# A macaron block of mixture-of-experts FFNs and attention: one pass picks the rows of two tiles and gathers 21, high parts come straight from x, rows are numbered by partition, and steps change places

## The chip, the cores and the metric

The kernel runs on one NeuronCore of a Trainium2 chip. The metric is the device time of one execution in microseconds. A core has five engines with a queue of instructions each: TensorE (PE, with its weight loads as PEld), VectorE (DVE), ScalarE (ACT), GpSimd (POOL) and SyncE (SP), which only starts transfers. They run side by side and meet at semaphores.

## The reference

Input x has 4 x 512 tokens of 128 numbers; all of it is fp32.

```python
x = x + 0.5 * ffn(layernorm(x))
x = x + attention(layernorm(x))
x = x + 0.5 * ffn(layernorm(x))

def ffn(x):                            # E = 8 experts, 128 -> 512 -> 128
    probs = softmax(x @ gate_w.T)
    top_w, sel = top_k(probs, 2)       # two experts for each token
    top_w = top_w / sum(top_w)
    h = gelu(x @ W1[e] + b1[e])        # exact gelu; needed for the chosen e alone
    y = h @ W2[e] + b2[e]
    out = sum over the chosen e of top_w[e] * y[e]
    return out + gelu(x @ sW1 + sb1) @ sW2 + sb2   # a shared expert for every token

def attention(x):                      # 8 heads of 16, 2 KV heads, batch of 4 sequences
    q, k, v = x @ Wq.T + bq, x @ Wk.T + bk, x @ Wv.T + bv
    scores = q . k / sqrt(16), causal, the 32 latest keys only
    m = max(scores.max(), sink_bias)
    attn = exp(scores - m) / (sum(exp(scores - m)) + exp(sink_bias - m))
    return (attn @ v) @ Wo.T + bo
```

## The kernel before

The two FFNs are one program that runs four passes, numbered ph 0 to 3. A pass is one FFN on one half of the tokens (1024, two blocks of 512): ph 0 and 1 are the first FFN, ph 2 and 3 the second. The attention of the two sequences of a half stands between its first and its second FFN. x stays in SBUF, as token t * 128 + p on partition p.

**A pass.** The normalised rows xn are split into a 16-bit high part (`pre_hi`, ScalarE) and a low part (`pre_lo`, VectorE), which stand side by side in xs; SP stores them to DRAM as xr. TensorE turns the high and low parts (key `tr`, L700) and forms the logits (`logits`). VectorE picks the two experts of a token, ranks it among those of the same expert (`pos` on TensorE counts over partitions, L748 and L751), and computes its slot (`place`). The 2048 slots and their padding are cut into 23 tiles of 128 that belong to one expert each. TensorE turns the slot table into lists of rows (`idx`, L762): from_row, the token of each slot, and to_row, where its result goes. These are the tiles' two sources: the first `PICKED[ph]` tiles are picked, that is, multiplied by one-hot matrices from xs in SBUF (`pick`, 16 products, L712, the one-hot from VectorE L1247, the eviction `pevict` on ScalarE L986); the others are gathered from xr by an indirect DMA of POOL (L531) and turned in pairs (`xtr`, four transposes, L727; `xevict`, L994). A pick needs no list of rows and can start before `idx`.

**A tile.** 12 first products with high and low parts (L617 to L619), four gelus on ScalarE (L926), eight fp32 second products (L653) and a bias product (L656), the eviction (L939), and a scatter by POOL to yd in DRAM (`give_back`, L539). The shared expert's units (first products L688 to L690, second L668 and L673, gelu L931) are put between the tiles; VectorE adds their result to x (`add_shared`, L1174). When the tiles of a pass are done SP brings yd back in two halves (`load_y`, L473, into the buffer stage), and VectorE adds the two weighted results of a token to x (`comb`, 16 operations for each of two halves, L1299). Then the norm of the next layer starts: VectorE's statistics, GpSimd's power (rstd, L520), VectorE's nmr (L1148), ScalarE's xn (L963).

**What sets the order.** The units of the four passes have a step each, in all 124: 0 to 29 for the first pass, 31 to 34 shared, 35 to 57 the tiles of pass 1, 62 to 84 those of pass 2, 93 to 115 those of pass 3, shared units between and behind. All that is not a unit has a place in a table of its engine (`PE_AT`, `ACT_AT`, `DVE_AT`, `POOL_AT`, `SP_AT`). A place n.006 to n.4 comes behind the first products of step n, n.5 and more behind the second products of the unit two steps before (LAG). So a place orders an engine's own instructions; it gives no time. TensorE's results of all extra steps go to a ring m of four PSUM banks in the order of PE_AT: the k-th waits till the (k-4)-th has been read. POOL starts the first eight gathers of a pass at step ROWS_FROM, and each later one when one of the eight buffers xg is free, in the order of the tiles; scatters come three steps after their tile's step.

## Time and profile before

| | us |
|---|---|
| median of 3 runs | 347.33 |
| lowest to highest | 346.01 to 348.64 |
| the profiled execution | 346.32 |
| its span | 344.6 |
| PE busy | 303.0 (88%) |
| ACT busy | 236.3 (69%) |
| DVE busy | 192.8 (56%) |
| POOL busy | 183.9 (53%) |

The span goes from the first to the last recorded instruction; 1.7 us of the execution's time lie around it. The granted clock of TensorE is a mean 0.994 of full speed. A matrix product shows its own length though the next has begun, so that a run of n products takes less than n times the length of one. In the timeline a row is the start, the length, the engine, the line, the operation and what it writes and reads; x48 is a row of 48 like instructions in a row, and a bracket is the idle time ahead of it and what ended it.

### The profile page before, as it was taken

The page shows a single profiled execution, that of the slowest core. Times are in us where ns is not written, and L with a number is a line of the kernel's source. Part 1 is how long each engine was busy: PE and PEld are TensorE (multiplying, and loading weights), DVE is VectorE, ACT ScalarE, POOL GpSimd, SP SyncE. Part 2 cuts the span into 40 slices and gives each one's busy share as a digit, 9 for nine tenths or more (in the row PEclk, how much of TensorE's full clock was granted, in tenths as well). Part 3 has the DMA queues.
Part 4 walks back from the last instruction along what each step waited for, and adds up shares of the span by engine and source line. Part 5 has one row for each costly group of instructions (what it writes and reads, how often), then busy time and mean ns, then how long its engine had stood idle before and what let it go on. Part 6 is the DMA issues. An engine that isn't in the chain of part 4 may idle for free.

```text
span 344.6 us, 11433 instructions
## 1 busy us (share of the span) xinstructions
PE 303.0 (88%) x3899; PEld 272.8 (79%) x3907; DVE 192.8 (56%) x662; ACT 236.3 (69%) x677; POOL 183.9 (53%) x199
## 2 busy tenths in 40 slices
PE   0596899999998987999988997969998799999995
PEld 0365799999987766899877885959987699998874
DVE  6999630059554579555699428884647992000006
ACT  4992468878468966969743897779684337787741
POOL 6200477777478587044524878861253057577720
PEclk9999999999999999999999999999999989999999
DMA  7594475654464244132237453342014527456133
GB/s 218 214 286 119 170 236 180 202 147 153 138 220 158 79 150 123 40 94 79 63 142 244 163 180 131 90 93 85 11 61 119 182 82 248 158 183 193 61 101 105
DMA packets 38521, 49.11 MB, mean 143 GB/s; under 512 B 5451, under 2 KB 22944, under 8 KB 38466
## 3 DMA queue, kind: packets, MB, share of 16 engines
q1 hardware_dynamic: 33192, 37.73, 32.2%
q0 software_dynamic: 5184, 10.63, 12.4%
q8 instruction: 34, 0.56, 0.7%
q14 instruction: 21, 0.17, 0.2%
q10 hardware_dynamic: 90, 0.03, 0.0%
HBM read 14.88 MB, written 9.18 MB: 70 GB/s over the span
## 4 chain that ended last, share of the span: by engine, by line
PE 46%; DVE 23%; issue 10%; ACT 10%; DMA 6%; POOL 4%; SPq 1%; ACTq 0%; DVEq 0%
PE y L653 15%; PE z L617 4%; DVE stage L1339 4%; PE m L848 4%; PE z L619 4%; PE z L618 3%; DMA xg<-xr,from_row 3%; ACT h L926 3%; PE m L712 3%; POOL xg L531 3%; PE y L668 3%; ACT xn L963 2%; PE m L836 2%; DMA x<-in_L_attn_x_dram 2%; DVE w L1319 1%
## 5 line engine op out<-in xcount | busy, mean ns | idle before, releaser
L926 ACT ACTIVATE h<-z,w_tile 128x128 f32<-128x128 f32 x368 | 105.4, 376 | 33.5 <-PE z L619 32.8
L539 POOL DMA_INDIRECT yd<-ysb,to_row x92 | 91.5, 995 | 62.0 <-ACT ysb L939 42.0
L531 POOL DMA_INDIRECT xg<-xr,from_row x70 | 70.3, 1005 | 73.7 <-issue 46.5
L653 PE MATMUL y<-w,h 128*128 x736 | 102.0, 281 | 0.3 <-ACT ysb L939 0.3
L653 PEld LDWEIGHTS y<-w,h 128*128 128x128 f32 x736 | 90.1, 192 | 2.1 <-issue 0.5
L617 PE MATMUL z<-xgt,w_tile 128*128 128x128 f16 x368 | 66.8, 220 | 7.3 <-issue 3.3
L619 PE MATMUL z<-xgt,w_tile 128*128 128x128 f16 x368 | 66.9, 220 | 0.0
L618 PE MATMUL z<-xgt,w_tile 128*128 128x128 f16 x368 | 66.8, 220 | 0.0
L617 PEld LDWEIGHTS z<-xgt,w_tile 128*128 128x128 f16 x368 | 36.1, 98 | 14.1 <-issue 10.3
L618 PEld LDWEIGHTS z<-xgt,w_tile 128*128 128x128 f16 x368 | 36.1, 98 | 0.3
L619 PEld LDWEIGHTS z<-xgt,w_tile 128*128 128x128 f16 x368 | 36.1, 98 | 0.0
L668 PEld LDWEIGHTS y<-w,h 128*128 128x128 f32 x256 | 33.4, 196 | 3.1 <-issue 0.3
L1174 DVE SCALAR_TENSOR_TENSOR x<-y,x 128x512 f32<-128x512 f32 x8 | 5.5, 687 | 52.4 <-PE y L673 52.1
L668 PE MATMUL y<-w,h 128*128 128x128 f32 x256 | 34.7, 281 | 0.0
L931 ACT ACTIVATE h<-z,sb 128x512 f32<-128x512 f32 x32 | 21.7, 685 | 14.9 <-PE z L690 14.9
L939 ACT ACTIVATE ysb<-y 128x128 f32<-128x128 f32 x92 | 26.5, 288 | 6.7 <-PE y L656 5.8
L712 PE MATMUL m<-onehot,xs 128*128 128x128 f16 x352 | 22.6, 219 | 4.3 <-DVE onehot L1247 4.3
L994 ACT ACTIVATE xgt<-m 128x512 f16<-128x512 f16 (+1 forms) x37 | 21.1, 583 | 7.3 <-PE m L727 6.3
L712 PEld LDWEIGHTS m<-onehot,xs 128*128 128x128 f16 x352 | 20.3, 98 | 6.0 <-issue 5.7
L986 ACT ACTIVATE xgt<-m 128x256 f16<-128x256 f32 x22 | 8.5, 384 | 21.2 <-PE m L712 20.5
L1165 DVE COPY xt<-m 128x256 f16<-128x256 f16 x32 | 7.1, 282 | 28.2 <-PE m L700 28.2
L963 ACT ACTIVATE xn<-x,nmr,rstd 128x128 f32<-128x128 f32 x48 | 19.8, 491 | 3.9 <-POOL rstd L520 2.7
(206 smaller groups left out, 542.6 us busy)
## 6 DMA issues: line engine op xcount, KB each, us to landing
w_tile<-w SPq DMA_DIRECT2D x92, 258.0 KB
stage<-yd SPq DMA_DIRECT2D x8, 512.0 KB, 4.6
stage<-in_L_ffn_W_dram SPq DMA_DIRECT2D x8, 256.0 KB, 6.3
xr<-xs SPq DMA_DIRECT2D x8, 256.0 KB, 2.4
w<-in_L_ffn_W_dram SPq DMA_DIRECT2D x8, 256.0 KB, 4.7
yd<-ysb,to_row POOLq DMA_INDIRECT x92
xg<-xr,from_row POOLq DMA_INDIRECT x70
x<-in_L_attn_x_dram SPq DMA_DIRECT2D x4, 256.0 KB, 4.6
```

The lines of the kernel that those rows point to most:

```text
L531: pool.indirect_dma_start(out=xg[:, g % XR, :], out_offset=None, in_=xr[ph], in_offset=bass.IndirectOffsetOnAxis(ap=from_row[:, ph, i:i + ...
L539: pool.indirect_dma_start(out=yd[ph], out_offset=bass.IndirectOffsetOnAxis(ap=to_row[:, ph, i:i + 1], axis=0), in_=ysb[:, r % YR, :], in_o ...
L617: pe.matmul(part, w[:, c, :], hi, start=(c == 0), stop=False, skip_group_check=True)
L618: pe.matmul(part, w[:, c, :], lo, start=False, stop=False, skip_group_check=True)
L619: op = pe.matmul(part, w[:, FC + c, :], hi, start=False, stop=True, skip_group_check=True)
L653: pe.matmul(to, h32[:, u % HB, c * P:(c + 1) * P], w2[:, bass.ds(e, 1), c, :].rearrange("p a d -> p (a d)"), start=(c == 0), stop=False, s ...
L668: op = pe.matmul(to[:, t * D:(t + 1) * D], h32[:, u % HB, t * P:(t + 1) * P], w2[:, SHARED, c, :], start=(c == 0 and t == 0), stop=False, ...
L712: op = pe.matmul(bank(k)[:, part * P:(part + 1) * P], xs[ph % 2][:, t, part * D:(part + 1) * D], onehot[:, o % OR, t, :], start=(t == 0 an ...
L926: op = act.activation(h32[:, u % HB, cols], z[:, u % 2, cols], ACT.Gelu, bias=bias[:, c:c + 1], scale=1 / WS)
L931: act.activation(h32[:, u % HB, :], z[:, u % 2, :], ACT.Gelu, bias=sb1[:, c:c + 1], scale=1 / WS)\
L939: act.activation(ysb[:, r % YR, :], y[:, Y_USE[u] % 2, 0:D], ACT.Copy).then_inc(y_used[Y_USE[u] % 2], 1)
L963: op = act.activation(xn[:, s, t, :], x[:, T + t, :], ACT.Identity, bias=nmr[:, s, t:t + 1], scale=rstd[:, s, t:t + 1])
```

## The change

1. `PICKED` goes from [6, 4, 4, 8] to [6, 2, 4, 8]: pass 1 picks two tiles, not four, and gathers 21, not 19. Two one-hots, 32 products and two evictions go, two gathers, one turn of a pair and its eviction come.
2. In passes 2 and 3 ScalarE writes the high parts straight from x (`pre_hi_of_x`), in four operations with the norm's scale and bias, where it wrote xn in 32 bits and then copied it to 16. VectorE makes the 32-bit rows (`rows_normed_32`, four operations just behind nmr) and subtracts as before.
3. `place` splits a slot into its tile and its lane by adding and taking away a large number, in three operations, not four.
4. The rows of yd are numbered so that the results of a partition's tokens stand side by side: `load_y` reads, for each half, one run of 4 KB for each partition, where it read four of 1 KB. GpSimd's table of the row numbers follows.
5. Places moved, below in the diff. Pass 1 makes its list of rows at step 29, not 33. `comb(2, 0)` goes ahead of the row numbers of pass 3.

```diff
-PICKED = [6, 4, 4, 8]
+PICKED = [6, 2, 4, 8]
...
 PE_AT = {
-    ('tr', 1, 0): 23.006, ('tr', 1, 3): 24.506, ('logits', 1): 25.006, ('pos', 1): 27.1538,
+    ('tr', 1, 0): 20.006, ('tr', 1, 3): 21.506, ('logits', 1): 22.006, ('pos', 1): 24.1538,
-    ('pick', 1, 0): 33.506, ('pick', 1, 1): 33.507, ('pick', 1, 2): 33.508, ('idx', 1): 33.509, ('pick', 1, 3): 33.51,
+    ('idx', 1): 29.506, ('pick', 1, 0): 33.506, ('pick', 1, 1): 33.507, ('xtr', 1, 1): 35.006,
-    ('turn_w',): 35.60047, ('xtr', 1, 2): 36.506, ('xtr', 1, 3): 37.506, ('xtr', 1, 4): 38.506,
+    ('turn_w',): 36.10047, ('xtr', 1, 2): 37.006, ('xtr', 1, 3): 37.506, ('xtr', 1, 4): 39.006,
-    ('v', 1): 43.508, ('qk', 1): 43.509,
+    ('qk', 1): 43.509, ('v', 1): 43.51,
-    ('logits', 2): 56.506,
+    ('logits', 2): 56.24508,
-    ('xtr', 2, 9): 77.006, ('scores', 3, 0): 77.007,
+    ('scores', 3, 0): 76.68095, ('xtr', 2, 9): 77.006,
-    ('tr', 3, 2): 86.004, ('tr', 3, 3): 86.00467, ('logits', 3): 86.67067, ('pos', 3): 88.004,
+    ('tr', 3, 2): 85.504, ('tr', 3, 3): 85.50467, ('logits', 3): 86.17067, ('pos', 3): 87.504,
-    ('xtr', 3, 9): 110.506,
+    ('xtr', 3, 9): 108.49707,
...
 ACT_AT = {
-    ('tanh', 1): 27.506, ('xn', 7): 84.006, ('xevict', 3, 9): 110.006, ('xevict', 3, 10): 112.006,
+    ('tanh', 1): 24.506, ('xn', 7): 83.68165, ('xevict', 3, 9): 107.99707, ('xevict', 3, 10): 111.27684,
...
 DVE_AT = {
-    ('wo',): 5.005, ('masks',): 9.006, ('comb', 2, 0): 91.0005,
+    ('wo',): 0.011, ('masks',): 7.79903, ('comb', 2, 0): 89.09955,
...
-    ('att_pow', 0): 34,
+    ('att_pow', 0): 36,
-    ('load_y', 0): 37.72666, ('load_y', 3): 123,
+    ('load_y', 0): 36.7, ('load_y', 3): 123.30307,
...
-                                 yd[ph][rows].rearrange("(t p k) d -> p t k d", p=P, k=2)).then_inc(yc_loaded[j], 16)
+                                 yd[ph][rows].rearrange("(p t k) d -> p t k d", p=P, k=2)).then_inc(yc_loaded[j], 16)
...
+            def pre_hi_of_x(g):
+
+                n = norm_no("pre", g)
+                ph, j = g // 2, g % 2
+                s, T = n % NR, TT * (g % NBLK)
+                act.wait_ge(n_rstd, n + 1)
+                act.wait_ge(n_nmr, n + 1)
+                act.wait_ge(rows_stored[ph - 2], 32)
+                act.wait_ge(m_ready, USE[("pick", ph - 2, PICKED[ph - 2] - 1)] + 1)
+                for t in range(TT):
+                    op = act.activation(xs[ph % 2][:, TT * j + t, 0:D], x[:, T + t, :], ACT.Identity,
+                                        bias=nmr[:, s, t:t + 1], scale=rstd[:, s, t:t + 1])
+                op.then_inc(n_xn, 1)
...
                     if name == "xn":
-                        normalized("pre", *arg)
-                        pre_hi(*arg)
+                        pre_hi_of_x(*arg)
...
+            def rows_normed_32(b):
+                n = norm_no("pre", b)
+                s = n % NR
...
+                dve.wait_ge(n_nmr, n + 1)
+                x_settled(b % NBLK)
+                for t in range(TT):
+                    op = dve.tensor_scalar(xn[:, s, t, :], x[:, TT * (b % NBLK) + t, :], rstd[:, s, t:t + 1],
+                                           nmr[:, s, t:t + 1], ALU.mult, ALU.add)
+                op.then_inc(rows_normed, 1)
...
-                dve.wait_ge(pre_hi_done, g + 1)
+                if g < NBLK:
+                    dve.wait_ge(pre_hi_done, g + 1)
+                else:
+                    dve.wait_ge(n_xn, n + 1)
+                    dve.wait_ge(rows_normed, g - NBLK + 1)
...
-                chained(dve.tensor_copy(sloti[:, :], slot32[:, :]), ph)
-                chained(dve.tensor_scalar(lanei[:, :], sloti[:, :], P - 1, None, ALU.bitwise_and), ph)
-                chained(dve.tensor_copy(lane[:, :], lanei[:, :]), ph)
-                chained(dve.tensor_tensor(start[:, :], slot32[:, :], lane[:, :], ALU.subtract), ph)
+                chained(dve.tensor_scalar(start[:, :], slot32[:, :], 0.5 - P / 2, TO_128, ALU.add, ALU.add), ph)
+                chained(dve.tensor_scalar(start[:, :], start[:, :], -TO_128, None, ALU.add), ph)
+                chained(dve.tensor_tensor(lane[:, :], slot32[:, :], start[:, :], ALU.subtract), ph)
```

The order of three places follows, before and then changed. The rows give a line, an operation, what it writes and reads and its size; the lines of the changed kernel are one to thirty higher.

GpSimd, from the last scatters of pass 0 to the second rstd of the first attention. yd<-ysb is a scatter, xg<-xr a gather, rstd a norm's power. Before:

```order
L539 DMA yd<-ysb,to_row 4992x128 x11
L531 DMA xg<-xr,from_row 128x256 x8
L520 TENSOR_TENSOR rstd<-ve,half 128x4
L539 DMA yd<-ysb,to_row 4992x128 x2
L531 DMA xg<-xr,from_row 128x256
L520 TENSOR_TENSOR rstd<-ve,half 128x4
```

Changed:

```order
L540 DMA yd<-ysb,to_row 4992x128 x11
L532 DMA xg<-xr,from_row 128x256 x8
L521 TENSOR_TENSOR rstd<-ve,half 128x4
L532 DMA xg<-xr,from_row 128x256
L540 DMA yd<-ysb,to_row 4992x128
L532 DMA xg<-xr,from_row 128x256
L540 DMA yd<-ysb,to_row 4992x128
L532 DMA xg<-xr,from_row 128x256
L521 TENSOR_TENSOR rstd<-ve,half 128x4
```

Between the two powers there are five indirect DMAs in place of three.

TensorE around step 77, where the third block's scores stand (m<-win,identb puts the mask into a bank, m<-k_hi,stage are the scores, m<-ident,xg the turn of a pair). Before:

```order
L656 MATMUL y<-wb,ones 128x128
L609 TENSOR_LOAD te
L609 ISA x2
L617 MATMUL z<-xgt,w_tile 128x128
...
L619 MATMUL z<-xgt,w_tile 128x128
L727 MATMUL m<-ident,xg 128x128 x4
L816 MATMUL m<-win,identb 128x512 x2
L688 MATMUL m<-k_hi,stage 128x64
```

Changed:

```order
L654 ISA
L654 MATMUL y<-w,h 128x128
L657 ISA
L657 MATMUL y<-wb,ones 128x128
L817 MATMUL m<-win,identb 128x512 x2
L689 MATMUL m<-k_hi,stage 128x64
L690 MATMUL m<-k_lo,stage 128x64
```

The twelve first products of step 77 and the four transposes behind them now come after the scores.

VectorE at the end of pass 3's router (told is the table that goes into idx, from_row and to_row the lists, x<-stage one combine operation of comb(2, 0)). Before:

```order
L1263 CAST told<-at_tile 128x16x23
L1247 TENSOR_TENSOR onehot<-coln,key 128x1024 x2
L1277 SCALAR_TENSOR_TENSOR padded<-m,pad 128x23
L1279 CAST from_row<-m 128x23
L1280 TENSOR_TENSOR to_row<-m,padded 128x23
L1174 SCALAR_TENSOR_TENSOR x<-y,x 128x512
L1299 SCALAR_TENSOR_TENSOR x<-stage,s_gate,x 128x128 x8
```

Changed:

```order
L1292 CAST told<-at_tile 128x16x23
L1276 TENSOR_TENSOR onehot<-coln,key 128x1024 x2
L1328 SCALAR_TENSOR_TENSOR x<-stage,s_gate,x 128x128 x8
L1306 SCALAR_TENSOR_TENSOR padded<-m,pad 128x23
L1308 CAST from_row<-m 128x23
L1309 TENSOR_TENSOR to_row<-m,padded 128x23
L1204 SCALAR_TENSOR_TENSOR x<-y,x 128x512
```

Eight combine operations have come ahead of the three operations that make the lists.

## Rows read from the trace of the kernel before

**Rows 1.** The page, parts 1 and 4: busy time, and the chain by engine

```profile
PE 303.0 (88%) x3899; PEld 272.8 (79%) x3907; DVE 192.8 (56%) x662; ACT 236.3 (69%) x677; POOL 183.9 (53%) x199
...
PE 46%; DVE 23%; issue 10%; ACT 10%; DMA 6%; POOL 4%; SPq 1%; ACTq 0%; DVEq 0%
```

**Rows 2.** Groups by form: busy us, mean ns of one, idle time ahead

```profile
L975 ACT ACTIVATE xs<-xn 128x512 f16<-128x512 f32 x8 | 5.0, 630 | 0.3
```

**Rows 3.** Timeline, start of pass 1 (start, length in us, engine, line, operation, [idle <-releaser])

```profile
88.76 2.98 PE L712 MATMUL m<-onehot,xs 128*128 128x128 f16 x48
89.10 0.97 POOL L539 DMA_INDIRECT yd<-ysb,to_row  x1 [0.30 <-issue]
...
92.85 0.92 SPq L473 DMA_DIRECT2D stage<-yd  x2
...
93.63 0.98 POOL L531 DMA_INDIRECT xg<-xr,from_row  x1 [3.56 <-issue]
```

**Rows 4.** The chain of waits: start us, us, what

```profile
99.93 4.68 DMA xg<-xr,from_row
...
185.75 3.00 DMA xg<-xr,from_row
```

**Rows 5.** Timeline, the first attention's norms

```profile
103.46 1.04 POOL L520 TENSOR_TENSOR rstd<-ve,half 128x4 f32<-128x4 f32 x1
...
104.65 0.28 PE L727 MATMUL m<-ident,xg 128*128 128x128 f16 x2 [1.02 <-DMA xg<-xr,from_row]
...
108.34 1.05 POOL L520 TENSOR_TENSOR rstd<-ve,half 128x4 f32<-128x4 f32 x1
...
112.40 1.64 ACT L963 ACTIVATE xn<-x,nmr,rstd 128x128 f32<-128x128 f32 x4
```

**Rows 6.** Timeline, VectorE and TensorE around the router of pass 2

```profile
157.57 0.69 DVE L1405 TENSOR_TENSOR x<-m,xres 128x512 f32<-128x512 f32 x1 [1.49 <-PE m L859]
...
175.11 0.19 DVE L1226 CAST sloti<-slot 128x16 int32<-128x16 f32 x1
...
182.13 0.70 PE L762 MATMUL m<-told,at_lane 128*128 128x69 f16 x16 [1.02 <-DVE told L1263]
```

**Rows 7.** Timeline, TensorE before the scores of block 3

```profile
226.04 0.40 PE L727 MATMUL m<-ident,xg 128*128 128x128 f16 x4 [1.99 <-DVE probs L1373]
...
226.87 0.38 PE L816 MATMUL m<-win,identb 128*128 128x512 bf16 x1 [0.42 <-DVE probs L1373]
```

**Rows 8.** Timeline, router of pass 3

```profile
259.06 0.61 PE L700 MATMUL m<-ident,xs 128*128 128x128 f16 x8 [0.76 <-DVE xs L1157]
...
276.02 1.09 PE L762 MATMUL m<-told,at_lane 128*128 128x69 f16 x16 [2.05 <-DVE told L1263]
...
278.45 1.00 POOL L531 DMA_INDIRECT xg<-xr,from_row  x1 [16.15 <-issue]
```

**Rows 9.** Timeline, the last gathered tiles of pass 3

```profile
307.25 0.98 POOL L531 DMA_INDIRECT xg<-xr,from_row  x1 [0.30 <-issue]
...
316.57 0.23 PE L617 MATMUL z<-xgt,w_tile 128*128 128x128 f16 x1 [0.69 <-ACT xgt L994]
...
320.81 0.23 PE L617 MATMUL z<-xgt,w_tile 128*128 128x128 f16 x1 [0.38 <-ACT xgt L994]
```

**Rows 10.** Timeline, VectorE at the end

```profile
336.43 4.54 DVE L1299 SCALAR_TENSOR_TENSOR x<-stage,s_gate,x 128x128 f32<-128x128 f32 x16
```

**Rows 11.** Timeline, VectorE operations beside GpSimd's

```profile
82.92 2.69 DVE L1257 TENSOR_SCALAR at_lane<-col,lane 128x128 f16<-128x128 f16 x16
83.91 0.97 POOL L539 DMA_INDIRECT yd<-ysb,to_row  x1 [0.30 <-issue]
...
118.72 1.19 DVE L1339 TENSOR_SCALAR stage<-q_hi,head 128x512 f16<-128x512 f16 x4
...
219.45 2.87 DVE L1339 TENSOR_SCALAR stage<-q_hi,head 128x512 f16<-128x512 f16 x4
220.28 1.28 POOL L545 TENSOR_TENSOR xres<-x,bo 128x512 f32<-128x512 f32 x1
```

128 lines of the change are left out of this document (64 added, 64 removed), and 3 rows, old and new, of the table PE_AT.

## The prediction

> **What bounds the kernel now.** The page comes first. TensorE works 88% of the span, and in the chain that ended last it holds 46% against 23% for VectorE and 10% for "issue" [rows 1]. So TensorE is the nearest thing to a bound, but it stands still for some tenth of the span, and the chain leaves it where a pass hands over to the next: a router or an attention block has to come back through VectorE, ScalarE or a gather. An edit is therefore worth what it changes at the wait that ends last at its own place, and busy time taken from another engine is worth nothing by itself. Second I read the groups by form for the price of one operation [rows 2], third the timeline at the six places where the changed order touches TensorE: the start of pass 1 [rows 3], the first attention behind it [rows 4, 5], the router of pass 2 [rows 6], the third block's scores [rows 7], the router of pass 3 [rows 8], the last gathered tiles [rows 9]; last the end [rows 10].
>
> **Start of pass 1: -0.5 us.** 48 one-hot products took 2.98 us, the last of them 0.22, so one costs (2.98 - 0.22) / 47 = 0.059 us [rows 3]. Two picks less are 32 products less; four transposes for the pair that is now gathered come back. 28 x 0.059 = 1.6 us of TensorE work goes, and the gap between the shared unit and the first routed one is all TensorE, so this is on the path. Two one-hots of 0.69 us and two evictions go beside it, hidden. But the pair must land in time. Now the first gather goes out at 93.63, after 3.56 us in which GpSimd had no row numbers to gather by [rows 3]. With idx(1) four steps earlier the numbers are there long before, and POOL is held by its last scatter instead: 89.10 + 0.97 + 0.30 = 90.4, 3.2 us earlier. The second gather of the pair starts a pitch later (0.97 + 0.30 = 1.3), at 91.65. Two landings in the chain took 4.68 and 3.00 us [rows 4], so it lands at 94.7 to 96.3. TensorE, 1.6 us ahead, gets to this transpose near 93.6 and waits 1.1 to 2.7 us, nearly all that it gained, taken at the short end because the queues carry little else yet. Next, POOL now issues five indirect DMAs between rstd(0) and rstd(1), where three stood. rstd(0) hangs on x of the first block, which comes from load_y and the shared unit, not on POOL, and stays at 103.46, so rstd(1) goes from 108.34 to 103.46 + 1.04 + 5 x 1.3 = 111.0. xn(1) started at 112.40 [rows 5]; 111.0 + 1.05 and a small nmr give 112.2 to 112.5, hence no loss, but no slack either. The transpose that waited 1.02 for a gather at 104.65 [rows 5] gets its data earlier by up to 1.02, and the shared products which fill that place now hide it. Ends: -3.0 (1.6, and 1.02, and 0.4 of first gathers that land at once) to +3.0 (rival D); I take -0.5, which is 1.6 - 1.1.
>
> **Router of pass 2: -0.6 us.** The slot numbers' chain loses one of four small linked operations (one 0.19 long [rows 6], so 0.2), and logits(2) stands a quarter of a step earlier. A step's first half is 12 products, 12 x 0.059 = 0.7, of which the move skips about half, 0.35. TensorE waited 1.02 us at idx(2) for told [rows 6], so both count until that wait is gone: -0.3 to -1.0. The same 0.2 in passes 0 and 1 lies beside the start-up and earlier steps: nothing. Against it, VectorE now writes the 32-bit rows itself, four operations of 128x128 for each block: at 4.54 / 16 = 0.284 us [rows 10] some 1.1 us each time, four times. It replaces nothing there. The covers are idle times like the 1.49 us before the residual add [rows 6]; without them up to +0.4 each.
>
> **Scores of block 3: +0.9 us.** Now TensorE does 12 first products, 0.7, and four transposes, 0.2, and then stands 0.42 us for a bank that VectorE's probs frees, behind a 1.99 wait for the same thing [rows 7]. The change puts the scores first and the products and transposes behind. They no longer fill that wait and follow it. So 0.7 + 0.2 = +0.9; at best 0 (VectorE gets its scores earlier, and what it does with them is the next wait), at worst +1.3 with the 0.42.
>
> **Router of pass 3: -1.6 us.** ScalarE no longer copies xn to 16 bits (0.63 each [rows 2]) before VectorE can subtract; TensorE waited 0.76 us for that subtraction [rows 8], so 0.63 comes off. xn(7) now goes ahead of a gelu and tr(3,2), tr(3,3), logits(3), pos(3) go half a step earlier: 0.7. The linked operation less: 0.2. Together 1.5 to 1.6. All of it counts, because TensorE waited 2.05 us at idx(3) for told [rows 8]: the rest, 0.4, stays as a wait. Ends: -0.8 (the half step already hidden behind VectorE's ranks) and -2.05. The eight combine operations of comb(2,0), 8 x 0.284 = 2.3 us, now stand on VectorE between told and the row numbers. The first gather, 278.45 [rows 8], becomes 278.45 + 2.3 - 1.6 = 279.2. Eight picked tiles come first there, and the gathered ones are first turned behind step 96: four tiles of 12 + 8 products (0.7 + some 0.9) and three picks of 16 x 0.059 after 277.1 make 286. The second gather starts at 280.5 and lands by 285.2 even at 4.68, so this is hidden.
>
> **Last gathered tiles: -0.9 us.** Two first products waited 0.69 and 0.38 us for ScalarE's eviction of a turned pair [rows 9]. The changed order does the turn of pair 9 two steps earlier and the eviction of pair 10 0.7 of a step: both gaps go, 1.07, less 0.2 for the odd collision. The later gather of pair 9 went out at 307.25 [rows 9]; the new turn stands two steps and a half of some 1.7 us and a picked gap ahead of the step of 316.57, at 310.9 by my estimate, so the gather may take 3.6 us. If it needs 4.7, 1.1 is lost: -1.1 to 0.
>
> **End and load_y: -0.1 us.** Each load_y half now moves one run of 4 KB for each partition rather than four of 1 KB. The last of them lands ahead of the final 16 combine operations (4.54 us from 336.43 [rows 10]), while TensorE still works on the last shared unit; whichever ends later stays. I take -0.1, ends -0.5 and +0.3 (SP's load_y(3) is moved 0.3 of a step later).
>
> **VectorE and GpSimd.** Four VectorE operations took 2.87 us where GpSimd's residual add ran and 1.19 us elsewhere; 16 others took 2.69 beside a scatter that kept its 0.97 [rows 11]. The added operations lie beside DMAs, so I cost nothing. The Trainium skill, "SBUF - State Buffer", section "SBUF: two separate sides", says in my words that a VectorE operation in a 2-port mode locks GpSimd out of the port pair, and then it can't write its DMA's descriptors. By that rule the four groups of added tensor_scalars would each push a scatter back by up to their own length, and my sum would be up to 0.5 us higher in passes 2 and 3 each, which lies inside rival C. With that rule the trace agrees for GpSimd's arithmetic (2.87 against 1.19 us), and disagrees for its DMAs (0.97 us beside the 16).
>
> **Sum.** -0.5 - 0.6 + 0.9 - 1.6 - 0.9 - 0.1 = -2.8 us. The profiled execution took 346.32 (span 344.6), so it would take 343.5. The median of the runs shown, 347.33, lies 1.0 above; on it the forecast is 344.5.
>
> **Rivals.**
>
> B, **pass 1's products come through.** The pair lands within 3 us of its issue, TensorE does not wait, and the 1.02 us wait at 104.65 goes too: -2.8 - 1.1 - 1.0 = -4.9, time 342.4, and down to 341 with pass 2 and the end at their good ends. For it: the gathers start 3.2 us earlier and the first DMA pair is alone. Against: landings near 4.7 are in the chain itself.
>
> C, **off the path.** What passes 2 and 3 gain before their routers is waited for again behind them, since VectorE has 4.5 us of added work and POOL's DMAs keep their pitch of 1.3; the swap costs its 0.9. Of the gains, 0.4 of pass 2, 1.2 of the third router and 0.5 of the late tiles are given back: -2.8 + 0.4 + 1.2 + 0.5 = -0.7, time 346.6. For it: the chain leaves TensorE for half of the span. It also covers the case that the high parts straight from x don't shorten anything, as VectorE's xn comes later than ScalarE's.
>
> D, **slower: a convoy in pass 1.** SP issues load_y at 92.85 [rows 3], 1 MB in packets now four times as long, just behind gathers that start at 90.4. If the second gather is caught behind it, it lands at 98, a long landing (4.68) and a pitch behind the issue of load_y, rather than near 94.7 or 95.1. TensorE loses 2.9 us, and the five DMAs before rstd(1) push xn(1) past 112.4 by one pitch, 1.3. With the swap at +1.3: -2.8 + 2.9 + 1.3 + 0.4 + 0.6 (pass 2's gain lost) = +2.4, time 349.7. It decides from the point where the pair lands later than 96.7, that is 5 us after its issue. The Trainium skill, "DMA: Bandwidth & Descriptors", section "Queues, rings and completion order", says that each DMA engine turns from queue to queue only when a packet is done; by that rule longer packets from SP hold up the gather's.
>
> **Chances and numbers.** Forecast 0.44, B 0.22, C 0.22, D 0.12. The forecast's own range is 342.5 to 346.5. The range over all: down to 340.8 (most of B) and up to 349.0 (all of C, a third of D). About 1%, 3.5 us, is what can be told from no change here: faster means under 343.9, slower over 350.8. Faster: B and 0.19 of the forecast's 0.44, 0.41. Slower: half of D and a little of C's tail, 0.08. Within: 0.51.
>
> **What the changed profile would show.** First product of pass 1's first routed tile 1.6 us earlier; first gather near 90.4; a wait of 1 us for a gather at the new transposes; rstd(1) near 111 and xn(1) within 0.3 us of 112.4. Told of pass 2 0.6 earlier against the step before. The wait before scores(3,0) near 3 us, and no transposes in it. No wait of 0.76 before tr(3,2); idx(3) waiting 0.4, not 2.05. Gaps of 0.69 and 0.38 gone. The forecast is wrong if a gap of over 2 us stands at the new transposes, if TensorE waits for a gather at 96.5, or if the scores come out no later than now.

## The result

The changed kernel took 351.97 us (median of 4 runs, 351.44 to 353.89), the kernel before 347.52 in the same comparison. The ratio is 1.016, with a 95% interval of 1.012 to 1.021: it is slower, by 1.6% or 5.6 us; the two medians lie 4.5 us apart. Times here and below are medians of all runs; a ratio leaves out the few slow runs, in which a lower granted clock goes with a longer time. The forecast was 344.5 with a range to 349.0, so the result lies outside the range; the case that came was rival D, the convoy in pass 1, which had a chance of 0.12 and a price of 349.7, still 2.3 us under what was measured.

The changed kernel's page, the parts that answer to [rows 1]:

```profile
span 349.7 us, 11390 instructions
PE 304.9 (87%) x3871; PEld 275.9 (79%) x3879; DVE 195.1 (56%) x672; ACT 234.2 (67%) x672; POOL 185.4 (53%) x201
...
PEclk9999999999989999999999999989989989999999
...
PE 56%; DVE 22%; issue 8%; DMA 6%; ACT 4%; POOL 3%; SPq 1%; ACTq 0%; DVEq 0%; POOLq 0%
```

The span is 349.7 where it was 344.6. TensorE has 28 products less than before and yet 1.9 us more of busy time (304.9 against 303.0): the same products ran slower. PEclk, the granted clock in tenths, has four eights where the kernel before had one; its mean is 0.980 against 0.994. The span less the busy time is 44.8 us against 41.6. So of 5.1 us of span 3.2 are idle time and 1.9 busy time; as 28 products less should have saved 28 x 0.059 = 1.6 us, the lower clock cost about 3.5 us of busy time by this estimate. Idle time and clock both come from few places, found by lining up the first product of every step in both traces. The changed kernel's lead (minus) or lag, in us:

```
step                                   lag
34  (before the first routed tile)    -1.2
36  (behind the new transposes)       +1.6
37                                    +2.8
44  (behind the first attention's q)  +4.1
62  (first tile of pass 2)            +3.1
76  (before the scores of block 3)    +3.5
78                                    +5.4
83  (behind the second attention)     +7.0
93  (first tile of pass 3)            +5.8
109                                   +6.8
113 (the last gathered tiles)         +5.1
123 (the last shared unit)            +5.1
```

The start of pass 1, to be read against [rows 3]; start, length in us, engine, line:

```profile
89.32 0.97 POOL L540 DMA_INDIRECT yd<-ysb,to_row  x1 [0.63 <-ACT ysb L940]
90.59 0.99 POOL L532 DMA_INDIRECT xg<-xr,from_row  x1 [0.30 <-issue]
91.82 0.82 SPq L474 DMA_DIRECT2D stage<-yd  x2
91.89 0.96 POOL L532 DMA_INDIRECT xg<-xr,from_row  x1 [0.30 <-issue]
...
97.36 0.28 PE L728 MATMUL m<-ident,xg 128*128 128x128 f16 x2 [3.04 <-DMA xg<-xr,from_row]
```

The first two gathers go out at 90.59 and 91.89, as forecast (90.4 and 91.65). Between them, 0.07 us before the second, SP issues load_y, a microsecond earlier than before (92.85). The second gather is there 5.4 us after its issue, and TensorE waits 3.04 us for it at the new transposes, where 1.1 was forecast. The packets by queue tell why (q0 software_dynamic is GpSimd's queue, q1 hardware_dynamic that of SP; packets, MB, share). From 92.9 to 95.8 us:

```profile
q1 hardware_dynamic: 245, 0.94, 97.7%
```

From 95.8 to 97.4 us:

```profile
q1 hardware_dynamic: 170, 0.34, 57.6%
q0 software_dynamic: 79, 0.18, 29.1%
```

For 2.9 us no packet of a gather moved. The 256 data packets of load_y start from 92.79 to 96.58, and GpSimd's queue comes back at 95.85, when 20 of them are still to start. The kernel before has the same pattern where it did no harm: its first gather, issued at 93.63, 0.78 us behind load_y [rows 3], landed at 98.53, 4.9 us later, and TensorE asked for it at 98.65.

What comes behind this wait is in the chain of waits (start, us, what), against [rows 4, 5]:

```profile
91.89 5.42 DMA xg<-xr,from_row
...
97.64 0.95 PE y L669 x8
...
102.34 0.23 PE y L674
...
102.59 0.06 DVE x L1204
...
107.12 1.11 POOL rstd L521
...
114.63 1.04 POOL rstd L521
```

The second product and the bias of the last shared unit of block 0 (L669, L674) stand on TensorE behind the transposes. Their result therefore comes at 102.57, VectorE adds it at 102.59 rather than at 98.85, and the norm's rstd(0) is 3.7 us late: 107.12, where the prediction had left it at 103.46. Some 1.5 of these 3.7 us are clock: in the run with the scores back, below, the same instructions go from the end of this wait to rstd(0) in 8.2 us with no stretch at the lower clock among them (96.39 to 104.63), and here in 9.8. GpSimd had then waited in its own queue, with gathers behind the wait:

```profile
107.12 1.11 POOL L521 TENSOR_TENSOR rstd<-ve,half 128x4 f32<-128x4 f32 x1 [6.77 <-DVE ve L1154]
108.42 1.02 POOL L532 DMA_INDIRECT xg<-xr,from_row  x1 [0.19 <-issue]
109.75 1.00 POOL L540 DMA_INDIRECT yd<-ysb,to_row  x1 [0.30 <-issue]
111.05 0.97 POOL L532 DMA_INDIRECT xg<-xr,from_row  x1 [0.31 <-issue]
112.33 0.99 POOL L540 DMA_INDIRECT yd<-ysb,to_row  x1 [0.30 <-ACT ysb L940]
113.63 0.97 POOL L532 DMA_INDIRECT xg<-xr,from_row  x1 [0.30 <-issue]
114.63 1.04 POOL L521 TENSOR_TENSOR rstd<-ve,half 128x4 f32<-128x4 f32 x1
```

6.77 us of idle time stand before rstd(0). Then the five indirect DMAs that the order put ahead of rstd(1) run, and rstd(1) comes at 114.63 (forecast 111.0), that is 6.3 us later than before, and xn(1) at 115.95 rather than 112.40. TensorE waits once more for the second of these gathers, issued at 111.05 (1.05 us, until 114.30). The second wait is thus the first one, handed on by GpSimd's queue; the run with load_y behind the pair, below, shows it, where the one goes with the other.

The clock, over the first of these places (columns: stretch, its length, busy us of PE, PEld, DVE, ACT, POOL with counts, granted clock, DMA share, GB/s):

```profile
95.00:96.00 1.00, 0.00 (x0) 0.00 (x0) 0.00 (x0) 0.00 (x0) 0.69 (x2) 1.00 1.05 270
97.00:98.00 1.00, 0.64 (x7) 0.65 (x8) 0.00 (x0) 0.32 (x1) 0.85 (x1) 1.00 0.58 206
98.00:99.00 1.00, 1.00 (x13) 0.99 (x12) 0.00 (x0) 1.00 (x5) 0.84 (x1) 0.77 0.29 86
99.00:100.00 1.00, 1.00 (x10) 0.82 (x7) 0.00 (x0) 0.48 (x3) 0.69 (x2) 0.50 0.17 29
100.00:101.00 1.00, 1.00 (x6) 0.78 (x5) 0.00 (x0) 0.98 (x4) 0.35 (x1) 0.50 0.25 37
102.00:103.00 1.00, 1.00 (x15) 0.87 (x15) 0.41 (x1) 0.00 (x0) 0.00 (x0) 1.00 0.08 29
```

TensorE was idle from 94.32 to 97.36, worked 1.2 us at the full level, 2.4 GHz, and from 98.54 to 101.95 the clock stood at half, 1.2 GHz. Products that start 0.056 us apart otherwise started 0.107 apart. The changed kernel's trace has four such stretches before its end, at 98.54, 231.66, 252.14 and 282.86, and each lasts 3.41 us; the one of before has one, at 275.89. Ahead of three of them lie waits of 3.04, 3.08 and, at idx(3), 1.60 us; ahead of the one at 252.14 stand an attention's many small products and no wait of 0.3 us or more in the 10 us before. The Trainium skill, "TensorE: Matmul & The Clock Gate", section "HAM oscillation — how this bites in real kernels", tells of work that starts at the lower clock each time that TensorE has waited for a transfer. This trace agrees in part: 3.41 us at half follow a wait of 3.04 us, but the work began at the full level and fell 1.2 us later, and in the run with the scores back the same gather's wait, 2.63 us there, has no such stretch behind it.

### The profile page after: what moved, and what is told of

Same layout as the page of the kernel before. It is cut to its first block, busy times and chain, and to the rows that moved or that the text cites. A ratio compares the mean times of both kernels' runs of the same rounds, so it can differ in the third digit from the quotient of the medians.

```text
span 349.7 us, 11390 instructions
## 1 busy us (share of the span) xinstructions
PE 304.9 (87%) x3871; PEld 275.9 (79%) x3879; DVE 195.1 (56%) x672; ACT 234.2 (67%) x672; POOL 185.4 (53%) x201
## 4 chain that ended last, share of the span: by engine, by line
PE 56%; DVE 22%; issue 8%; DMA 6%; ACT 4%; POOL 3%; SPq 1%; ACTq 0%; DVEq 0%; POOLq 0%
PE y L654 19%; PE z L618 5%; PE z L620 5%; PE z L619 4%; PE m L849 4%; DMA xg<-xr,from_row 4%; DVE stage L1368 3%; PE y L669 3%; PE m L713 2%; PE m L837 2%; DVE x L1328 2%; PE m L728 2%; DMA x<-in_L_attn_x_dram 2%; ACT h L927 2%; PE m L689 2%
## 5 line engine op out<-in xcount | busy, mean ns | idle before, releaser
L532 POOL DMA_INDIRECT xg<-xr,from_row x72 | 72.2, 1003 | 69.9 <-issue 44.7
L654 PE MATMUL y<-w,h 128*128 x736 | 103.9, 285 | 0.6 <-DVE x L1204 0.6
L654 PEld LDWEIGHTS y<-w,h 128*128 128x128 f32 x736 | 91.9, 195 | 2.5 <-issue 0.7
L618 PE MATMUL z<-xgt,w_tile 128*128 128x128 f16 x368 | 68.1, 222 | 6.4 <-issue 4.0
L620 PE MATMUL z<-xgt,w_tile 128*128 128x128 f16 x368 | 68.3, 223 | 0.0
L619 PE MATMUL z<-xgt,w_tile 128*128 128x128 f16 x368 | 68.2, 222 | 0.0
L618 PEld LDWEIGHTS z<-xgt,w_tile 128*128 128x128 f16 x368 | 36.6, 99 | 11.7 <-issue 8.0
L669 PEld LDWEIGHTS y<-w,h 128*128 128x128 f32 x256 | 34.4, 201 | 3.2 <-issue 0.3
L619 PEld LDWEIGHTS z<-xgt,w_tile 128*128 128x128 f16 x368 | 36.5, 99 | 0.4
L620 PEld LDWEIGHTS z<-xgt,w_tile 128*128 128x128 f16 x368 | 36.6, 100 | 0.0
L669 PE MATMUL y<-w,h 128*128 128x128 f32 x256 | 35.4, 285 | 0.0
L713 PE MATMUL m<-onehot,xs 128*128 128x128 f16 x320 | 20.7, 220 | 3.9 <-DVE onehot L1276 3.9
L713 PEld LDWEIGHTS m<-onehot,xs 128*128 128x128 f16 x320 | 18.9, 99 | 5.1 <-issue 4.5
L521 POOL TENSOR_TENSOR rstd<-ve,half 128x4 f32<-128x4 f32 x12 | 13.2, 1104 | 17.5 <-DVE ve L1154 17.4
L998 ACT ACTIVATE xgt<-m 128x256 f16<-128x256 f32 x20 | 7.7, 386 | 20.2 <-PE m L713 20.2
L657 PE MATMUL y<-wb,ones 128*128 x92 | 20.3, 221 | 0.0
```

Of the source, the lines that this page charges most:

```text
L532: pool.indirect_dma_start(out=xg[:, g % XR, :], out_offset=None, in_=xr[ph], in_offset=bass.IndirectOffsetOnAxis(ap=from_row[:, ph, i:i + ...
L618: pe.matmul(part, w[:, c, :], hi, start=(c == 0), stop=False, skip_group_check=True)
L619: pe.matmul(part, w[:, c, :], lo, start=False, stop=False, skip_group_check=True)
L620: op = pe.matmul(part, w[:, FC + c, :], hi, start=False, stop=True, skip_group_check=True)
L654: pe.matmul(to, h32[:, u % HB, c * P:(c + 1) * P], w2[:, bass.ds(e, 1), c, :].rearrange("p a d -> p (a d)"), start=(c == 0), stop=False, s ...
L669: op = pe.matmul(to[:, t * D:(t + 1) * D], h32[:, u % HB, t * P:(t + 1) * P], w2[:, SHARED, c, :], start=(c == 0 and t == 0), stop=False, ...
```

## The experiments

Each ratio below is to the kernel before, from runs of the same chip; differences in us between two kernels are taken from their ratios, 1% being 3.46 us. The mean granted clock tells how many low stretches a run had, since one of 3.41 us takes 0.005 off it. Over 104 runs of the kernel before the median is 345.0 us at a mean clock of 1.0 (3 runs), 345.6 at 0.995, 346.3 at 0.99, 348.0 at 0.985 and 350.1 at 0.98: 0.6 to 2.1 us for each stretch, 1.3 in the mean. The clock was not set in these runs, so this goes together and is not shown as cause. The stretches also differ between two executions of one kernel, so the lag of one trace at one step is good to a microsecond or two only.

**Scores back.**

```diff
-    ('scores', 3, 0): 76.68095,
+    ('scores', 3, 0): 77.007,
```

> The changed kernel with the scores of block 3 back behind the first products of step 77 and the turn of pair (2, 9), as before the change. Theory T (long idle stretches of TensorE are paid twice: once as idle time, and once more because behind some of them the granted clock stands at 1.2 GHz for some 3.4 us): the idle of 3.08 us before the scores shrinks to the 2.0 and 0.4 of before, the stretch at the lower level that follows at 231.5 goes, and the total falls by 1.9 (what step 78 lost against before) to 3.5 us (if the stretch at 252 goes too), to 348.5 to 350.1 us. Rival W (only waits count, the clock follows nothing in the order): it falls by 0.9, to 351.0, and the three extra stretches stay where they are.

348.74 us, ratio 1.004 (1.000 to 1.008): 4.2 less than the changed kernel. TensorE's wait is 2.09 us and not 3.08, and this run's trace still has low stretches, at 136, 228 and 249. The total fell a little further than theory T had it; the stretches did not go one by one as it had said. Most of the fall is not the swap's. Up to step 76 both kernels run the same instructions, and this trace is already 2.0 us ahead there (lag 1.5 against 3.5), mostly because its wait at the new transposes is 2.63 us and has no low stretch behind it. From step 76 to 93 it gains 0.8 us more, near the 0.9 of the forecast.

**Pass 1 back.**

```diff
-PICKED = [6, 2, 4, 8]
+PICKED = [6, 4, 4, 8]
```

with all places of pass 1, load_y(0), att_pow(0), masks and wo those of before.

> The changed kernel with pass 1 as before: four picks, and all places of pass 1's router, of its first gathers, of load_y(0), the masks and att_pow(0) those of before. Theory T: the 4.0 us by which step 44 stands later go, the stretch at the lower clock at 98.5 with them: 348.0 us. Rival W: only the wait of 3.0 less the 1.6 of products, so 1.4 less, 350.6. Rival L (the loss comes from the new yd numbering or the high parts, whatever pass 1 does): no change, 352.

344.90 us, ratio 0.994 (0.991 to 0.998). 7.6 us come back, more than theory T's 4.0, and what is left of the change is faster than the kernel before, by 2.0 us. L falls, and so does W.

**Idle time filled.**

```diff
+FILL = {35: 4, 76: 4}
...
-                for c in range(FC):
+                for c in [c for _ in range(1 + FILL.get(STEP[u], 0)) for c in range(FC)]:
```

> The changed kernel with useless work in two idle stretches of TensorE: the twelve first products of step 35 (ahead of the transpose that waits 3.04 us for a gather) and of step 76 (ahead of the scores that wait 3.08 us) are done five times, 4 x 0.67 = 2.7 us more each, with the same result. Theory T: the waits shrink to some 0.3 us, what follows them begins no later, and the stretches at 1.2 GHz behind them are gone: each gives back 1.2 to 1.7 us, so 2.4 to 3.4 less, 348.6 to 349.6 us. Rival W: nothing is gained, and the 0.3 by which the repeats may overrun is lost: 352 to 353, with the stretches at the lower clock where they were.

347.76 us, ratio 1.003 (0.999 to 1.006). 96 useless products more, and 4.7 us less. The wait and the clock behind it:

```profile
96.58 0.28 PE L729 MATMUL m<-ident,xg 128*128 128x128 f16 x2 [0.57 <-DMA xg<-xr,from_row]
```

```profile
98.00:100.00 2.00, 2.00 (x22) 1.75 (x20) 0.00 (x0) 1.66 (x7) 1.07 (x2) 1.00 0.19 33
100.00:102.00 2.00, 2.00 (x28) 1.90 (x26) 1.71 (x5) 0.82 (x3) 0.00 (x0) 1.00 0.67 229
```

TensorE waits 0.57 us for the same gather, and where the changed kernel ran at half it runs at 1.00. Theory T's step holds here: the transfer was no faster (5.6 us from issue to landing), the shared unit's result came at the better clock. The gain is over its 2.4 to 3.4, and 1.0 us of it stands in the trace at step 34, ahead of the first repeat; the three low stretches at 98.54, 231.66 and 252.14 are all gone; one of its own at 135 and the one at 278.5 are there. Rival W had 352 to 353.

**load_y one place later.**

```diff
-    ('load_y', 0): 36.7,
+    ('load_y', 0): 37.72666,
```

> The changed kernel with load_y(0) back at its old place in SP's queue, behind one more weight load, so some 2 us later (near 93.9 rather than 91.8), after the second gather of the pair (91.89) has written its descriptors. Theory T with the convoy: the gather lands within 3.5 us, near 95.2 rather than 97.3, TensorE's wait at the new transposes falls from 3.04 to about 1, no stretch at the lower clock follows, and x of the first block still is ready in time: 2 + 1.3 less, 348.7 us. Rival: the gather is late because of its own queue (two gathers back to back), not of load_y: the wait stays 3, 352 us, or up to 353.5 as load_y now lands late.

349.44 us, ratio 1.008 (1.005 to 1.011), but it does not test the convoy: SP had its weight loads behind it by 87.4 and issued load_y at 91.73, since it waits for the last scatter to land and not for its turn. The wait at the transposes is the same:

```profile
91.73 0.82 SPq L474 DMA_DIRECT2D stage<-yd  x2
...
97.41 0.40 PE L728 MATMUL m<-ident,xg 128*128 128x128 f16 x2 [3.01 <-DMA xg<-xr,from_row]
```

Why it lies 2.7 us under the changed kernel this run does not tell; the four runs of that kernel spread by 2.5 us. So the changed kernel may have been measured some microseconds too slow, and a gain taken against it is less certain than its size looks.

**load_y behind the pair.**

```diff
+                else:
+                    for g in range(len(GATHERS)):
+                        old = UNITS[ROUTED[GATHERS[g]]]
+                        if old.ph == 1 and PICKED[1] <= old.i < PICKED[1] + 2:
+                            sp.wait_ge(gathered[g % XR], 16 * (g // XR + 1))
```

> The changed kernel with one wait more: SP issues load_y(0) only when the first two gathers of pass 1 have landed. (The run with the later place in SP's queue did not test this: SP had nothing to do ahead of load_y there and issued it at 91.73 as before.) Convoy theory: the second gather, issued at 91.9, lands within 3.3 us near 95.0, not 97.3; TensorE's wait at the new transposes falls from 3.04 to some 0.9 us; load_y starts near 95 and lands near 99, in time for the combine at 99.5 to 100, so x of the first block is 2 to 3 us earlier; no stretch at the lower clock behind the short wait. 3 to 4 less than the changed kernel, a ratio to the kernel before of 1.003 to 1.007. Rival (the gather is late by its own making, or the loss is elsewhere): the wait stays over 2.5 and the ratio 1.013 to 1.02, or worse because load_y is late.

347.42 us, ratio 1.000 (0.996 to 1.004), 5.5 less than the changed kernel and 2.8 less than the run before, which had the wait as well:

```profile
92.47 0.96 POOL L537 DMA_INDIRECT xg<-xr,from_row  x1 [0.31 <-issue]
...
94.62 0.69 PE L733 MATMUL m<-ident,xg 128*128 128x128 f16 x4
...
95.06 0.82 SPq L479 DMA_DIRECT2D stage<-yd  x2
```

The second gather, issued at 92.47, has landed at 94.98, 2.5 us later, and within the four transposes from 94.62 TensorE stands for 0.1 us, where 0.9 was expected. What hangs on it comes back too: rstd(0) at 103.26, rstd(1) at 110.75 and xn(1) at 112.08, where the prediction had 111.0 and 112.2 to 112.5, and the second wait for a gather is gone (the same four transposes run in one piece from 110.74). At step 44 this kernel is 3.9 us ahead of the changed one. This is the convoy, shown by moving nothing but the time of load_y (and of the weight load that follows it in SP's queue). It was not taken away but moved: the fourth gather, issued at 94.98 just ahead of load_y, lands 5.3 us later, at 100.30, and costs TensorE 0.86 us. The mean clock of these runs is 0.981, no better than the changed kernel's, so here the gain owes nothing to fewer low stretches.

**The pair early.**

```diff
-    return max(free, ROWS_FROM[UNITS[ROUTED[GATHERS[g]]].ph])
+    ph, _, i, _ = UNITS[ROUTED[GATHERS[g]]]
+    if ph == 1 and i < 4:
+        return 31
+    return max(free, ROWS_FROM[ph])
```

> The changed kernel with the two gathers of the new pair issued two steps earlier, ahead of the last scatters of pass 0, so that no load_y is in the queues. Convoy theory: both land before TensorE comes to the transposes (near 94), the wait of 3.04 is gone, load_y goes out 2.6 us later (behind the two gathers' POOL time) and lands near 98.5, before the combine needs it. 4 to 5 less than the changed kernel, ratio 1.000 to 1.004. Rival: the later scatters and load_y take the place of the wait, x of the first block is as late as now, ratio 1.01 or more.

346.44 us, ratio 0.997 (0.993 to 1.002). As the convoy theory said: load_y goes out at 94.72, no wait is left at the transposes, and step 44 is 4.1 us ahead of the changed kernel. By the ratio it is 6.5 us faster, more than the 4 to 5 expected.

**load_y in pieces of 1 KB.**

```diff
-                                 yd[ph][rows].rearrange("(p t k) d -> p t k d", p=P, k=2))
+                                 yd[ph][rows].rearrange("(t p k) d -> p t k d", p=P, k=2))
```

and the table of row numbers that goes with it.

> The changed kernel with the rows of yd numbered as before, load_y in 1 KB pieces. Convoy by bytes (the gather waits until the 1 MB of load_y is through, whatever its pieces): the second gather still lands 5 us or more after its issue, the wait at the new transposes stays near 3, and the time is that of the changed kernel within 0.5 us. Convoy by packet (queues take turns packet by packet, so 4 KB packets hold the gather up four times as long as 1 KB ones): the gather lands within 3.5 us, the wait falls under 1.5, and 2 to 3.5 us go.

350.37 us, ratio 1.013 (1.008 to 1.017), and the same wait:

```profile
91.86 0.92 SPq L474 DMA_DIRECT2D stage<-yd  x2
...
98.01 0.28 PE L728 MATMUL m<-ident,xg 128*128 128x128 f16 x2 [3.46 <-DMA xg<-xr,from_row]
```

3.46 us, not under 1.5. The gather lands 5.85 us after its issue, and again no packet of GpSimd's queue starts from 92.86 to 96.14. Longer pieces do not make the convoy; they shorten it, as load_y takes 5.9 us from issue to landing in pieces of 1 KB and 5.3 in pieces of 4 KB. The Trainium skill ("DMA: Bandwidth & Descriptors", "Queues, rings and completion order") says that each DMA engine takes turns between its queues, a packet at a time. The trace shows no such turns: of load_y's 256 packets 236 started before the next one of the gathers did. The records do not name the engine of a packet, so the overlap of the last 20 can be engines that had finished their share. Whether the gather's packets wait at the engines or are written later, the trace does not tell.

**High parts copied as before.**

```diff
-                        pre_hi_of_x(*arg)
+                        normalized("pre", *arg)
+                        pre_hi(*arg)
```

and VectorE's 16 operations left out.

> The changed kernel with the high parts of passes 2 and 3 copied from xn by ScalarE as before, VectorE without its 16 added operations. By the prediction's step (the copy of 0.63 us stood ahead of the router of pass 3) the time rises by 0.6, plus 0.3 in pass 2. Rival: VectorE's added operations cost as much as the copy gave, and nothing changes, or the time falls by up to 1 us, most at step 86 to 88, where the changed kernel lost 1 us for one step.

351.44 us of 4 runs, ratio 1.010 (1.002 to 1.018). With so wide an interval nothing can be told from it; it was done again without the convoy, below.

**Both back.** Pass 1 and the scores as before, all else changed.

> The changed kernel with pass 1 as before and the scores of block 3 back behind step 77: only the other parts of the change are left (routers of passes 2 and 3, late tiles, numbering of yd, high parts, place). By the prediction's terms these are -0.6 - 1.6 - 0.9 - 0.1 = -3.2 us against the kernel before, ratio 0.991. Since the run with pass 1 alone undone stood at 0.9942 with the scores in front, theory T (an idle stretch costs its length and, at times, a stretch at the lower clock) gives 1 to 2.5 less than that: 0.987 to 0.991. Rival (the loss by the swap in the changed kernel was only there because pass 1 had gone wrong): no further gain, 0.994.

344.10 us, ratio 0.993 (0.989 to 0.997): 2.4 us under the kernel before. The same within the intervals as pass 1 back alone.

**Both back and filled.**

```diff
+FILL = {73: 2, 77: 3}
+FILL_SHARED = {92: 2}
```

> The same, with the first products of steps 73 and 77 done three and four times and those of the shared step 92 three times, which fills TensorE's waits before the second block's scores (1.5 us), before the turn that waits for probs (2.0) and before idx(3) (1.6) with useless products. Theory T: the mean granted clock rises toward 0.995, and 1 us goes against the run without it for each stretch at the lower level that is avoided: 0.5 to 1.5 us less. Rival W: the same time or up to 1 us more, as gelus of these steps come later.

343.10 us (6 runs, 342.32 to 343.66), ratio 0.990 (0.985 to 0.995), the best of all. Its profile has no low stretch before the end:

```profile
span 340.9 us, 11581 instructions
...
PEclk9999999999999999999999999999999999999999
```

The mean clock of the runs is 0.996, where it was 0.988 without the fill, and 1.1 us went, as theory T said; the two intervals overlap, so the order of the two is likely rather than shown.

**The kernel before, filled.**

```diff
+FILL = {73: 2, 77: 3}
+FILL_SHARED = {92: 3}
```

> The kernel before with the same fills (and four times for step 92, whose wait is 2.05 us here) and nothing of the change. Theory T: the granted clock of the runs rises from a mean of 0.990 to 0.995 or more, and the time falls by about 1 us, ratio 0.997. Rival W: 1.000 to 1.003.

345.91 us, ratio 0.997 (0.994 to 1.001), mean clock 0.997 against 0.990: what T gave for time and clock, with an interval that just takes in no change.

**Both back, high parts copied.**

> As the first of these four, with the high parts of passes 2 and 3 copied from xn as before. By the prediction the copy of 0.63 us stands ahead of the router of pass 3 and comes back: 0.6 to 0.9 us more than that run. Rival: idle VectorE time pays for nothing and the added operations do delay the scatter and nmr behind them: same time or up to 0.5 less.

344.88 us, ratio 0.9945 (0.991 to 0.998) against 0.9932: 0.5 us, of the sign and nearly the size that the prediction gave the high parts, well inside both intervals. Left open.

**Pass 1 alone on the kernel before.**

```diff
-PICKED = [6, 4, 4, 8]
+PICKED = [6, 2, 4, 8]
```

with the changed places of pass 1.

> The kernel before with nothing but pass 1 of the change (two picks, its places, load_y(0), att_pow(0), masks). If the loss is all in pass 1's convoy, as undoing it in the changed kernel says: 5 to 6 us slower than before, ratio 1.015 to 1.019, with a wait of about 3 us at the new transposes and one low stretch more a run. If a part of it needs the rest of the change (4 KB pieces of load_y, swap): under 3.5 us, 1.010.

353.14 us, ratio 1.019 (1.011 to 1.027): 6.5 us, all of the loss and more, with load_y in 1 KB pieces. Both waits and the clock:

```profile
97.18 0.28 PE L728 MATMUL m<-ident,xg 128*128 128x128 f16 x2 [2.93 <-DMA xg<-xr,from_row]
```

```profile
115.93 0.29 PE L728 MATMUL m<-ident,xg 128*128 128x128 f16 x1 [2.94 <-DMA xg<-xr,from_row]
```

```profile
96.00:104.00 8.00, 6.82 (x59) 6.24 (x60) 1.58 (x5) 3.46 (x11) 3.35 (x4) 0.79 0.50 163
112.00:124.00 12.00, 9.06 (x79) 7.06 (x78) 1.37 (x3) 6.20 (x16) 8.95 (x9) 0.72 0.28 93
```

The second wait, for a gather among GpSimd's five DMAs, is 2.94 us here, and the clock is at half from 98.13 for 3.41 us and from 115.20 for 6.83.

**Swap alone on the kernel before.**

```diff
-    ('xtr', 2, 9): 77.006, ('scores', 3, 0): 77.007,
+    ('scores', 3, 0): 76.68095, ('xtr', 2, 9): 77.006,
```

> The kernel before with nothing but scores(3,0) ahead of the first products of step 77 and the turn of pair (2, 9). By the prediction's step +0.9; with the clock (an idle of 3.1 to 3.4 us in one piece, followed by a stretch at the lower level more often than the 2.0 of before) up to +2: ratio 1.0026 to 1.006. Rival, from comparing the two runs with pass 1 as before (0.9942 with the scores in front, 0.9932 without): +0.3, ratio 1.001.

347.14 us, ratio 1.003 (1.000 to 1.006): +1.0, the +0.9 of the prediction, with an interval that just takes in no change. TensorE waits 3.50 us before the scores in one piece.

**The pair early, scores back, filled.**

> The changed kernel with the pair's two gathers early, the scores back, and steps 73, 77 and 92 filled. If pass 1 of the change is a gain once its convoy is out of the way (1.6 us of products less): 1 to 1.5 less than the best so far (0.990), 0.986. If it is none: 0.990 or more, as the pair moved ahead delays the last scatters and load_y by 2.6 us.

344.40 us, ratio 0.994 (0.991 to 0.998). 28 products less, and no faster than with four picks (0.990 to 0.993). A wait of 1.51 us for a gather, the convoy at its new place, has come, which ends at 99.92, and low stretches from 102 to 109: with pass 1 changed and its pair out of the convoy, its saved products buy nothing that can be measured.

The parts add up: +6.5 (pass 1 alone), +1.0 (swap alone) and -2.4 (the rest, both back) make +5.1; the changed kernel was measured at +5.6, by its ratio. Each part has an interval of 1 to 3 us to either side, so this agreement is weak support.

## Why the prediction was wrong

**What bounds the kernel.** TensorE and its waits at the handovers: this held. What was lost shows at the places that were looked at; what was gained shows in part at another, the steps of the first attention. What the reading left out is that an idle stretch can be paid twice. The kernel before has only one low stretch in its trace, and the sum valued each wait at its length: the clock was a term put at nothing.

**Start of pass 1: forecast -0.5, measured +6.5 by itself (3.9 to 9.3) and +7.6 within the change.** This step failed, in three places.
- "Waits 1.1 to 2.7 us, taken at the short end because the queues carry little else yet": load_y was issued at 91.82, because it waits for the last scatter's landing, and 1 MB lay ahead of the second gather. Landing 5.4 us, wait 3.04. The reason given for the short end, queues that carry little else, was false; the landing lay outside even the long end, which took landings of 3.00 and 4.68 us from gathers issued 4 us and more behind a load_y.
- "rstd(0) hangs on x of the first block, not on POOL, and stays at 103.46": true of what it hangs on, but x of the first block waits for a second product that the order puts behind the new transposes. It came 3.7 us late, 1.5 of them by the clock. The prediction followed the tile that waited for the gather and not the work that stood behind it on TensorE.
- The five DMAs before rstd(1) were counted rightly (6.4 us from the end of one rstd to the other, forecast 6.5), but they began 3.7 us late, and a gather among them kept TensorE waiting again. Without the convoy rstd(1) came at 110.75, forecast 111.0.

Rival D named the convoy and its place, and its landing at 98 was near the 97.3 measured, if partly by luck: its own terms, 92.85 + 4.68 + 1.3, give 98.8. It decided "from the point where the pair lands later than 96.7". The cause it took from the Trainium skill, longer packets, is not the one: 1 KB pieces held the gather up as long. It was given too little chance, and its price, 2.9 + 1.3, left out the late x and the clock.

**Router of pass 2: forecast -0.6.** From step 57 to step 63 the changed kernel gained 0.4, with pass 1 back 0.0; TensorE's wait at idx(2) is 1.02 in both. The term was too large, or not there; runs of 0.3% spread can't tell more.

**Scores of block 3: forecast +0.9, measured +1.0** by itself. Its wait was 3.08 us in the changed kernel, "near 3" in the forecast, against 1.99 and 0.42 in [rows 7]. In the changed kernel the swap back gave 4.2 us by the ratio, but by the lag behind step 76 only 0.8; the rest lies ahead of the edit, in the clock and in the few runs of the changed kernel.

**Router of pass 3: forecast -1.6.** With pass 1 back, steps 79 to 93 take 39.4 us and not 40.6: -1.2, three quarters of the forecast. With a low stretch near 250 in both, in the runs with the changed order and in swap alone, they take 41.0 and 42.2, -1.2 again. But the changed kernel's wait at idx(3) is

```profile
281.77 0.40 PE L763 MATMUL m<-told,at_lane 128*128 128x69 f16 x7 [1.60 <-DVE told L1292]
```

1.60 us where 0.4 was forecast: TensorE's own work ahead of it also came earlier.

**Last gathered tiles: forecast -0.9, not there.** The gaps of 0.69 and 0.38 [rows 9] are gone, and in the changed kernel's own trace the lag falls from 6.1 at step 104 to 5.1 at step 113. But this trace is the odd one, late enough for the gather of pair 9 to be there in time. In traces with no low stretch between steps 93 and 113 the order of before takes 42.6 and 42.7 us (before filled, swap alone), and the changed order 43.1 to 43.3 (pass 1 back, both back and filled, scores back, pair early, 1 KB): +0.5. TensorE waits for that gather in each of them, 1.19 us in the best kernel:

```profile
307.23 0.29 PE L738 MATMUL m<-ident,xg 128*128 128x128 f16 x2 [1.19 <-DMA xg<-xr,from_row]
```

The turn of pair 9 was moved to where its gather has not yet landed; the prediction had named this loss, at up to 1.1, and put it at the end of its range.

**The first attention: no term, some -2.5.** With pass 1 back the trace gains 2.5 us between steps 36 and 57, and with both back and filled again 2.5; swap alone gains 0.9 there and before filled loses 0.4. By step 40 it is 1.3 us, where the wait of 1.02 at 104.65 [rows 5] has become 0.25 and the 0.55 behind it 0.18. With pass 1 back the first gather lands 3.7 us after its issue and not 4.9, as load_y ahead of it is through in 4.7 us from its issue, 5.3 in the kernel before. Which part of the change does the rest is open.

**End: forecast -0.1, measured 0.0** (7.7 us from the last shared unit's first product to the end in both).

**VectorE beside GpSimd.** Four of the added operations ran right beside a scatter:

```profile
262.43 1.03 POOL L540 DMA_INDIRECT yd<-ysb,to_row  x1 [0.21 <-issue]
262.46 1.11 DVE L1173 TENSOR_SCALAR xn<-x,rstd,nmr 128x128 f32<-128x128 f32 x4
```

1.03 us for the scatter, where others take 0.97, and its first packet starts 1.60 us after it, where those of four others near it start after 1.54 to 1.55. Nothing was the right price at this place. With the rule from the Trainium skill ("SBUF — State Buffer", "SBUF: two separate sides") the trace disagrees again for indirect DMAs: a lock-out would have shown as up to the 1.11 us of VectorE's four, and 0.06 are there.

The forecast's sum without pass 1 was -2.3, and the run with pass 1 back shows -2.0 (-3.2 to -0.8). That the sum holds is luck: the scores and the router of pass 3 came near their forecasts, pass 2's term and the last tiles' did not come, and a gain in the first attention that had no term made up for them. The miss itself is one wait, priced at a third of its length and with nothing behind it.

## What to carry to other kernels

When a step is moved so that an engine will wait for a transfer, list what else becomes ready to be issued in the same microsecond, above all a large transfer that hangs on an event and not on its place in a queue; and follow the instructions queued behind the waiting one on its engine, as well as who waits for those. A saved microsecond of TensorE work is worth nothing if it is saved in front of a wait. If idle stretches of 2 us or more are left on TensorE, try to fill them with a repeated harmless product: in two pairs of kernels the runs were 1.1 and 0.9 us faster with it, at a higher mean clock, though neither difference is clear of its interval. And compare the lag at the step of the edit: what two traces differ by ahead of it, the edit did not do.

## What the hardware showed

- TensorE's granted clock falls to 1.2 GHz in stretches of 3.41 us, at times two on end (6.83), in one run after a given wait and not in another: 3.04 us idle before 97.36 brought one in the changed kernel and 2.63 before 96.39, at the same place, none with the scores back; 2.66 us idle at 134.5 brought none in the changed kernel, 2.00 us at 132.3 brought one with the scores back. What can be told is the count over many runs: a mean clock of 0.981 in the changed kernel and 0.990 in the one before, and over the runs of the one before some 1.3 us more for each stretch.
- A gather issued within 0.3 us of a 1 MB load did not start moving until some 90% of that load's packets had started, and landed 5.4 us after its issue with the load in pieces of 4 KB and 5.9 in pieces of 1 KB; with no load beside it, it landed in 2.5.
- A wait in GpSimd's queue for VectorE (6.77 us) holds up the gathers behind it, and so comes back as a second wait of TensorE, of 1.05 us in one kernel and, with 6.68, of 2.94 in another; with load_y behind the pair the wait in the queue is 2.23 us and the second wait is gone.
